# An embedding tower's interaction kernel: two sets of four PSUM banks, the second gram moved behind the first, four tables' ids loaded instead of spread by matmul

**Profiler page.** The page is one execution under the profiler, slowest core; times in us unless marked ns, Lnnn a source line. Parts: engine busy times, 40 slices in busy tenths (PEclk is TensorE's granted clock), DMA queues, the critical chain, the costliest instruction groups (busy, mean ns, idle before and its releaser), DMA issues.

```text
span 118.0 us, 2457 instructions
## 1 busy us (share of the span) xinstructions
PE 106.7 (90%) x937; PEld 85.4 (72%) x937; DVE 88.0 (75%) x171; ACT 81.7 (69%) x151; POOL 71.5 (61%) x72
## 2 busy tenths in 40 slices
PE   4999989999999999999997894959997999998971
PEld 3777767688778788885896782849885888986840
DVE  5589469969985999899998989990789505088421
ACT  4457799999975993699795989963789070386110
POOL 2877777878777787778777777767777400000000
PEclk9999999999999999999999999999999999999999
DMA  1689999999999999211122111212212200000000
GB/s 37 191 242 246 237 246 264 249 256 238 248 242 304 245 280 272 68 44 44 44 56 61 45 50 51 60 44 64 53 44 63 54 0 0 8 0 0 0 0 1
DMA packets 7963, 13.72 MB, mean 116 GB/s; under 512 B 2632, under 2 KB 4150, under 8 KB 7952
## 3 DMA queue, kind: packets, MB, share of 16 engines
q1 hardware_dynamic: 5904, 9.37, 31.7%
q0 software_dynamic: 2048, 4.20, 13.8%
HBM read 13.56 MB, written 0.00 MB: 115 GB/s over the span
## 4 chain that ended last, share of the span: by engine, by line
PE 60%; DVE 19%; SPq 6%; DMA 5%; issue 4%; ACT 4%; DVEq 0%; ACTq 0%
PE gram L434 10%; PE gram L395 8%; PE gram L390 8%; DVE dots L787 7%; DMA hot_rows<-in_tbl 5%; SPq L310 5%; PE turned L412 4%; PE layer L395 3%; PE h_turned L395 3%; PE layer L390 3%; PE h_turned L390 3%; DVE hot_lo L747 2%; PE layer L463 2%; PE layer L460 2%; PE layer L465 2%
## 5 line engine op out<-in xcount | busy, mean ns | idle before, releaser
L356 POOL DMA_INDIRECT rows<-in_tbl,ids_all x64 | 70.6, 1103 | 20.7 <-issue 19.2
L760 DVE TENSOR_SCALAR onehot<-hot_ids_all,row_no 125x1024 fp32r<-125x1024 f32 x41 | 28.6, 744 | 0.8 <-PE h_turned L395 0.7
L747 DVE TENSOR_TENSOR hot_lo<-hot_rows,hot_hi 125x1280 fp32r<-125x1280 f32 (+2 forms) x11 | 14.5, 1315 | 5.3 <-ACT hot_hi L595 5.3
L787 DVE COPY dots<-gram 32x160 f32<-32x160 f32 (+3 forms) x40 | 11.6, 290 | 8.0 <-PE gram L434 7.4
L595 ACT CAST hot_hi<-hot_rows 125x1280 fp32r<-125x1280 f32 (+2 forms) x11 | 12.6, 1142 | 3.3 <-DMA hot_rows<-in_tbl 3.3
L637 ACT COPY dots<-gram 32x160 f32<-32x160 f32 (+3 forms) x40 | 10.9, 274 | 3.6 <-PE gram L434 3.1
L412 PE MATMUL turned<-ident,rows 128*128 128x128 f32 x64 | 9.7, 276 | 2.4 <-DVE feat_even L775 1.8
L412 PEld LDWEIGHTS turned<-ident,rows 128*128 128x128 f32 x64 | 7.5, 140 | 5.1 <-issue 2.6
L390 PE MATMUL gram<-onehot,hot_hi 125*128 125x512 f32 x34 | 11.0, 404 | 0.0
L395 PE MATMUL gram<-onehot,hot_lo 125*128 125x512 f32 x34 | 10.6, 394 | 0.3 <-DVE hot_lo L747 0.3
L390 PE MATMUL layer<-onehot,hot_hi 125*128 125x512 f32 x24 | 10.5, 436 | 0.0
(11 more groups left out here) (123 smaller groups left out, 208.8 us busy)
## 6 DMA issues: line engine op xcount, KB each, us to landing
hot_rows<-in_tbl SPq DMA_DIRECT2D x16, 280.0 KB
w_dots<-in_w_strips SPq DMA_DIRECT2D x3, 512.0 KB, 9.5
rows<-in_tbl,ids_all POOLq DMA_INDIRECT x64, 2.6
hot_rows<-in_tbl SPq DMA_DIRECT2D x4, 168.0 KB
hot_rows<-in_tbl SPq DMA_DIRECT2D x16, 32.5 KB
w_dense<-in_W_top SPq DMA_DIRECT2D x2, 256.0 KB, 9.8
w_mid<-in_W_top SPq DMA_DIRECT2D x1, 512.0 KB, 11.9
dense_rows<-in_r_dense_features SPq DMA_DIRECT2D x1, 256.0 KB, 4.9
```

The lines of the kernel that those rows point to most:

```text
L356: pool.indirect_dma_start(rows[:, n % ROW_SLOTS, i, :], None, tables[f], bass.IndirectOffsetOnAxis(ap=ids_all[:, t, f:f + 1], axis=0)).the ...
L747: nc.vector.tensor_sub(hot_lo[q % 2][:, 0:pair, 0:blocks_of(q), :], hot_rows[0:HOT_P, q % RING, 0:pair, 0:blocks_of(q), :], hot_hi[q % 2][ ...
L760: nc.vector.tensor_scalar(onehot[0:HOT_P, n % ONES, 0:pair], hot_ids_all[:, first:first + pair, :], row_no[:, LAYOUTS.index(BLOCKS[p]), a ...
L787: last = nc.vector.tensor_copy(dots_block(s, r, SLOT, steps_of(r), banks), gram_block(s, SLOT, slice(LONE + r, FEATS, QUAD), banks))
```

**Starting point.**

| | us |
|---|---|
| median of 3 runs | 120.61 (120.31 to 120.78) |
| the profiled execution: time, span of its profile | 119.76, 118.0 |
| busy: TensorE (PE), DVE, ACT, GpSimd (POOL) | 106.7, 88.0, 81.7, 71.5 |
| PE busy from 0 to 60 us of the span | 57.9 of 60 |
| PE busy from 60 to 80, 80 to 100 and 100 to 118 us | 15.8 of 20, 19.3 of 20, 13.7 of 18 |
| DVE busy from 30 to 45, 45 to 55 and 55 to 60 us | 13.3 of 15, 9.7 of 10, 5.0 of 5 |
| POOL idle between gathers ("issue") | 19.2 |
| granted clock of TensorE | 0.99 to 1.00 in every stretch |

**Computes.**

```python
e = jnp.stack([tbl_0[ids[:, 0]], ..., tbl_25[ids[:, 25]]], axis=1)      # 512 x 26 x 128
combined = jnp.concatenate([r_dense_features[:, None, :], e], axis=1)    # 512 x 27 x 128
interactions = jnp.einsum('bnd,bmd->bnm', combined, combined)            # a gram for each sample
z = jnp.concatenate([r_dense_features, interactions[:, TRIU_I, TRIU_J]], axis=1)   # 351 dots a sample
h = jnp.concatenate([z, r_dense_features], axis=1)                       # 512 x 607
h = jnp.maximum(h @ W_top1 + b_top1, 0.0)                                # 512
h = jnp.maximum(h @ W_top2 + b_top2, 0.0)                                # 256
y = h @ W_top3                                                           # 512 x 1
```

**Change tried.**

- PSUM is divided into two sets of four banks. The gram of tile 0 is in the first set, those of tiles 1 to 3 in the second; transposes, the first layer and the transposed layer use the set that is free in their stage.
- On TensorE the gram of tile 1 comes right behind that of tile 0; first layers 0 and 1 follow, then the gram of tile 2. The halves of the first `spread` are gone. The transposes of tiles 2 and 3 have other places among them.
- Only the ids of the first three pairs of hot tables (six tables) are spread by matmul. Those of the last two pairs (chunks 7 to 10) come by one transfer to 125 partitions, as 16-bit integers, and the one-hot comparisons read them as such.
- ACT starts the first two transfers, the gathers' ids first; SP starts with the hot tables.
- The dense features arrive transposed, so TensorE does not turn them; ACT makes their high part from SBUF.
- The low parts of a chunk are made in two pieces, the first of two blocks.
- The low weights for the dots have a buffer of their own; four of six are made in the loop over the hot chunks (after chunks 7 to 10) and no more behind it.
- `feats` writes with the feature as the inner index in place of the sample.

```diff
-SPREAD_AFTER = {1: 2, 3: 3, 5: 4}
+SPREAD_PAIRS = 3
+SPREAD_AFTER = 1
+IDS_AFTER = 7
+SPREAD = sum(len(pair) for pair in HOT_PAIRS[:SPREAD_PAIRS])
+LOW_CUT = 2
-TURNS_IN = [{2: (2, 2), 4: (2, 3)}, {1: (3, 0), 3: (3, 1)}, {0: (3, 2), 4: (3, 3)}]
+TURNS_IN = [{}, {3: (2, 3)}, {1: (3, 2)}]
+TURN_H1_AFTER = 2
+W_LOW_AFTER = {7: [0], 8: [1], 9: [2], 10: [3]}
+HOT_EARLY = 9
...
+        late_ids_all = sb("late_ids_all", [HOT_P, HOT - SPREAD, BATCH], INT16)
...
-        turned = ps("turned", [P, 2, GROUP, P])
-        gram = ps("gram", [P, GRAM_BANKS, H1])
-        layer = ps("layer", [P, H1])
-        h1_turned = ps("h1_turned", [P, K2, P])
+        first_set = ps("first_set", [P, GRAM_BANKS, H1])
+        second_set = ps("second_set", [P, GRAM_BANKS, H1])
+        grams = [first_set, second_set, second_set, second_set]
+        def turned(t):
+            banks = second_set if t < 2 else first_set
+            return banks[:, 0:2, :].rearrange("p i (g b) -> p i g b", b=P)
+        layer = first_set[:, 2, :]
+        h1_turned = first_set[:, 3, :].rearrange("p (k b) -> p k b", b=P)
...
-            sp.dma_start(hot_ids_int, hot_ids[:, :]).then_inc(hot_ids_loaded, 16)
-            sp.dma_start(ids_all[:, :, :], ids.rearrange("(p t) f -> p t f", t=TILES)).then_inc(ids_loaded, 16)
             for q in range(len(CHUNKS)):
                 load_hot(q)
                 if q == DENSE_AFTER:
-                    sp.dma_start(dense_rows[:, :, :], dense.rearrange("(p t) d -> p t d", t=TILES)).then_inc(
-                        dense_loaded, 16)
+                    sp.dma_start(denseT[:, :, :], dense_cols.rearrange("d (t b) -> d t b", b=P)).then_inc(dense_loaded, 16)
+                if q == IDS_AFTER:
+                    sp.dma_start(late_ids_all[:, :, :].rearrange("p h b -> p (h b)"),
+                                 late_ids.rearrange("(o h) b -> o (h b)", o=1).broadcast_to(
+                                     [HOT_P, (HOT - SPREAD) * BATCH])).then_inc(late_ids_loaded, 16)
...
             dot_inputs(0)
             dot_banks(0, 0, GRAM_BANKS)
+            pe.wait_ge(hotT_ready, PAIRS)
+            dot_inputs(1)
+            dot_banks(1, 0, GRAM_BANKS)
+            pe.wait_ge(dots_vec, 1)
+            pe.wait_ge(dots_act, 1)
             turn(2, 0)
             turn(2, 1)
-            pe.wait_ge(hotT_ready, PAIRS)
             pe.wait_ge(dense_lo_ready, 1)
             pe.wait_ge(dsum_lo_ready, 1)
-            first_layer_dense(0)
-            dot_inputs(1)
-            pe.wait_ge(half_vec, 1)
-            pe.wait_ge(half_act, 1)
-            dot_banks(1, 0, GRAM_BANKS // 2)
-            pe.wait_ge(dots_vec, 1)
-            pe.wait_ge(dots_act, 1)
-            dot_banks(1, GRAM_BANKS // 2, GRAM_BANKS)
-            first_layer(0, dense_done=True)
+            first_layer(0)
+            turn(2, 2)
+            first_layer(1)
...
             dot_inputs(2)
-            dot_banks(2, 0, GRAM_BANKS // 2)
-            turn_h1(0)
-            dot_banks(2, GRAM_BANKS // 2, GRAM_BANKS)
-            first_layer(1)
+            dot_banks(2, 0, GRAM_BANKS)
             second_layer(0)
+            turn(3, 0)
+            turn(3, 1)
             first_layer(2)
             second_layer(1)
+            turn(3, 3)
             dot_inputs(3)
...
+            act.dma_start(ids_all[:, :, :], ids.rearrange("(p t) f -> p t f", t=TILES)).then_inc(ids_loaded, 16)
+            act.dma_start(hot_ids_int, hot_ids[:, :]).then_inc(hot_ids_loaded, 16)
             act.wait_ge(ident_ready, 1)
...
             for q in range(len(CHUNKS)):
-                hot_onehots(q, range(1))
-                hot_lower(q)
-                hot_onehots(q, range(1, vec_blocks(q)))
+                for n, (a, b) in enumerate(low_pieces(q)):
+                    hot_onehots(q, range(n, n + 1))
+                    hot_lower(q, a, b)
+                hot_onehots(q, range(len(low_pieces(q)), vec_blocks(q)))
...
+                for k in W_LOW_AFTER.get(q, []):
+                    w_lower(k)
...
-                nc.vector.tensor_copy(featT_by_feat[t % 2][:, at:at + GROUP], turned[:, 0, :, :]).then_inc(feat_vec, 1)
+                nc.vector.tensor_copy(featT[t % 2][:, :, at:at + GROUP], turned(t)[:, 0, :, :].rearrange("d g b -> d b g")
+                                      ).then_inc(feat_vec, 1)
...
-            spread_banks(slice(0, GRAM_BANKS // 2), 1).then_inc(half_vec, 1)
-            spread_banks(slice(GRAM_BANKS // 2, GRAM_BANKS), 2).then_inc(dots_vec, 1)
+            spread(0)
             dots_lower(0)
-            for k in range(W_EARLY, STEPS):
-                w_lower(k)
+            spread(1)
+            feats(2, 0)
+            dots_lower(1)
+            h1_copy(0)
```

More of the change, by code:

```diff
@@ L8 @@
 INT32 = mybir.dt.int32
+INT16 = mybir.dt.int16
 ALU = mybir.AluOpType
@@ L92, in used_to, with low_pieces, low_to @@
     return sum(blocks_of(i) for i in range(q)) + c
+def low_pieces(q):
+    ends = sorted({0, min(LOW_CUT, blocks_of(q)), blocks_of(q)})
+    return list(zip(ends, ends[1:]))
+def low_to(q, n=0):
+    return sum(len(low_pieces(i)) for i in range(q)) + n
 def vec_blocks(q):
@@ L133, in strip_rows, with build @@
     return out + [(u, v - 1, pair_row(u, v)) for v in range(1, LONE) for u in range(v)]
-def build(nc, ids, hot_ids, tables, dense, w1, w_strips, b1, w2, b2, w3, out):
+def build(nc, ids, hot_ids, late_ids, tables, dense_cols, w1, w_strips, b1, w2, b2, w3, out):
     ctx = ExitStack()
@@ L200, in build @@
         y_all = sb("y_all", [P, TILES])
-        turned = ps("turned", [P, 2, GROUP, P])
-        gram = ps("gram", [P, GRAM_BANKS, H1])
-        layer = ps("layer", [P, H1])
-        h1_turned = ps("h1_turned", [P, K2, P])
[L206 to L212, removed]
+        first_set = ps("first_set", [P, GRAM_BANKS, H1])
[6 more added lines that the diff above has]
+        h1_turned = first_set[:, 3, :].rearrange("p (k b) -> p k b", b=P)
+        layer2 = first_set[:, 3, 0:H2]
+        hot_sum = [[second_set[:, 2, :], second_set[:, 3, :]], [first_set[:, 2, :], first_set[:, 3, :]]]
+        ids_spread = [first_set[0:HOT_P, 0:2, :], second_set[0:HOT_P, 0:2, :]]
         spare_y = sb("spare_y", [P, 1])
-        last_turned = [gram[:, k, 0:P] for k in range(K2)]
-        last_layer2 = layer[:, 0:H2]
+        last_halves = [first_set[:, h, 0:H1 // 2] for h in range(2)]
+        last_turned = [second_set[:, k, 0:P] for k in range(K2)]
+        last_layer2 = first_set[:, 2, 0:H2]
         ids_loaded = sem("ids_loaded")
@@ L221, in build @@
         ids_spread_done = sem("ids_spread_done")
-        ids_copied = [sem(f"ids_copied_{p}") for p in range(PAIRS)]
+        ids_copied = [sem(f"ids_copied_{p}") for p in range(SPREAD_PAIRS)]
+        late_ids_loaded = sem("late_ids_loaded")
         dense_loaded = sem("dense_loaded")
@@ L284, in build, with gram_block, dots_block, ids_there @@
         featT_by_feat = [f.rearrange("d b n -> d n b") for f in featT]
-        def gram_block(s, rows, slots, banks=slice(0, GRAM_BANKS)):
-            return gram[SLOT * s:SLOT * s + rows, banks, 0:PER_BANK * PAIR * FEATS].rearrange(
+        def gram_block(t, s, rows, slots):
+            return grams[t][SLOT * s:SLOT * s + rows, :, 0:PER_BANK * PAIR * FEATS].rearrange(
                 "n a (g v m) -> n v m a g", v=PAIR, m=FEATS)[:, s % PAIR, slots]
-        def dots_block(s, r, rows, steps, banks=slice(0, GRAM_BANKS)):
+        def dots_block(s, r, rows, steps):
             first = HALF * (s // PAIR)
             return dots[SLOT * r:SLOT * r + rows, 0:steps, first + s % PAIR:first + HALF:PAIR].rearrange(
-                "n k (a g) -> n k a g", a=GRAM_BANKS)[:, :, banks]
+                "n k (a g) -> n k a g", a=GRAM_BANKS)
+        def ids_there(engine, p):
+            if p < SPREAD_PAIRS:
+                engine.wait_ge(ids_copied[p], 2 if p == 0 else 1)
+            else:
+                engine.wait_ge(late_ids_loaded, 16)
+        def ids_of(p):
+            at, end = slot(HOT_PAIRS[p][0]), slot(HOT_PAIRS[p][-1]) + 1
+            if p < SPREAD_PAIRS:
+                return hot_ids_all[:, at:end, :]
+            return late_ids_all[:, at - SPREAD:end - SPREAD, :]
         block = ctx.enter_context(nc.Block())
@@ L366, in spread_ids @@
             def spread_ids(p):
[L368 to L369 removed]
+                if p == 2:
+                    pe.wait_ge(ids_copied[0], 2)
                 for h, f in enumerate(HOT_PAIRS[p]):
@@ L391, in hot @@
                                          start=a + c == 0, stop=False)
-                    if c == 0:
-                        pe.wait_ge(lo_ready, q + 1)
+                    for n, (first, end) in enumerate(low_pieces(q)):
+                        if c == first:
+                            pe.wait_ge(lo_ready, low_to(q, n + 1))
                     for h in range(pair):
@@ L405, in turn @@
                 if j % 2 == 1:
[L406 to L409, removed]
+                    if (t, j) != (0, 1):
```

(83 more changed lines are left out.)

81 lines of the change are left out of this document (31 added, 50 removed).

**Estimate beforehand.** It took TensorE to bound the kernel until the first gram and the gathers to bound it near the end. The fourth gram at 96.7 instead of 98.84 us, with 19 us behind it unchanged, took 2.1 off 120.6: 118.5 us, between 116.9 and 120.0.

**Outcome.** Slower: a run takes 4.8% more time than it did.

The changed kernel takes 126.65 us (median of 4 runs) against 120.69 us for the kernel before (median of 4 runs, too): 1.0479 times as long, 95% interval 1.0401 to 1.0557. Its profiled execution took 126.56 us, with a span of 124.8. Single executions of one kernel scatter by up to 7 us; a ratio here compares only the executions within about 1.5% of the fastest of their kernel, and the medians of all executions stand beside it in the experiments.

A forecast was written before the change was run, and what follows sets the result against it.

The forecast's parts named there:

- the new order of grams and first layers: First to third gram on TensorE: first layer 1 and third gram end near 83 us, against 88.7 before; some five microseconds ahead.
- The copying-out of tile 0's dots: Between first and third gram, TensorE idles about four microseconds while dots are copied out; the second gram was to hide it.
- the 19 us behind the start of the fourth gram: From the fourth gram's start to the kernel's end: claimed to stay 19 us.
- the stage of the hot tables: Before the first gram: four id matmuls and the dense transposes go, about 1.8 us less TensorE work.
- what eats up the lead near the end: Tile 3's transposes wait for its last two gathered groups, near 90.5 and 95.5 us; most of five microseconds lost again.
- The way to a slower kernel that the forecast named: DVE's hot loop: four more low weights, 16-bit one-hots at 1.05 us not 0.74; some 6 us later, about 121.8; slower 0.12.
- the forecast 96.7: Fourth gram's start: near 96.7 us in place of 98.84, with ids perhaps 0.4 us sooner and less behind the last transpose.

**Why the prediction was wrong.**

The forecast was 118.5 us, 2% faster. Measured were 126.65 us, 4.8% slower.

- **Right: the new order of grams and first layers puts TensorE about five microseconds ahead.** From the start of the first gram to the point where the third gram, that of tile 2, and first layer 1 are both done it took 29.35 us before and 24.70 after, 4.65 less. The copying-out of tile 0's dots does hide behind the second gram. Also right: the 19 us behind the start of the fourth gram stay (19.16, then 18.94).
- **Wrong, and the main cause: the stage of the hot tables was to end sooner, by the 1.8 us of TensorE's work that the change takes away, and ended 5.95 us later** (first gram at 65.28 instead of 59.33 us). The forecast took four id matmuls and the dense transposes off TensorE and left out what replaces the id matmuls: one transfer of 500 KB, to 125 partitions, on the queue that also carries the weight strips. The first weight strip then landed 13.8 us after its issue instead of at most 11.7, and ACT, whose program makes that strip's high part ahead of the next chunk's, stood 4.9 us; TensorE ran dry. Three runs show it, each with one edit: with the same transfer in parts of 112 and 13 partitions the first gram came at 60.83 us (1.0008 times the kernel before), with the same transfer to 128 partitions at 60.04 us (1.0188 times), and with the strip left late but ACT's work on it one chunk later at 60.72 us (0.9962 times). The third shows that the delay acts through ACT's order; the first two, that it comes from how 125 rows are laid over the DMA engines, not from the bytes. The Trainium skill, "DMA: Bandwidth & Descriptors", section on why a DMA increments its semaphore by 16, says that a copy uses the largest number of engines up to 16 that divides the slowest dimension of both of its sides. Worked out from that, an estimate, it is 5 for 125, 16 for 112 and for 128, and 13 for 13. The runs agree with it, and so do the packets on SP's queue: 5870 with one transfer to 125, 24 more in two parts, and 14 more, 3 of them rows, with 128, which fits 5 engines for 125 if each engine adds one packet to a transfer.
- **Wrong in the same step: TensorE was taken for what ends this stage.** Even with the late ids in two parts the first gram comes at 60.83 us, 1.5 us later than before. In that run DVE is busy for all of the 20 us from 40 to 60 us, TensorE for 18.73, and the chain of waits runs through DVE from 36.89 to 56.88 us; before, it ran through TensorE from 30.00 to 49.61 us. Three of the four low weights that the change moved into DVE's loop stand in that stretch and move it by 0.60 us each, 1.8 us. That is about what the way from ACT's high part of chunk 7 to the first gram grew by (23.57 us before, 25.24 in that run). This is read from the rows; no run takes the low weights out of the loop again.
- **Wrong: what eats up the lead near the end.** The forecast said that the last two groups of gathered rows set the transposes of tile 3, at 90.5 and 95.5 us. The gathers began 0.48 us later than before, where the forecast had 0.4 sooner, and yet ended 3.2 us sooner, at 89.82 us; TensorE waited for something else: the transpose in first layer 2 needs a buffer that DVE's first feature copy of tile 3 frees, and the new order has that copy behind the low dots and a last layer. That cost 2.3 us of standing, and then a matmul came every 0.43 instead of 0.23 us (granted clock 0.57 from 97 to 101 us). With the copy moved up by two entries the way from the end of the third gram to the fourth took 11.93 us instead of 15.88, and the kernel 1.0304 times the kernel before instead of 1.0479. The forecast counted TensorE's work and the gathers there, and never set DVE's list against it. The 11.93 us are still 1.8 more than the 10.16 before: the dots of tile 2 are now copied out and split in the open, 3.83 us behind the third gram, and two groups of transposes of tile 3 moved into this stretch. So of the 4.65 us gained ahead of it some 2.9 are a gain of the whole.
- **The way to a slower kernel that the forecast named: half right.** One-hots on 16-bit ids were to be slower; they took 755 ns against 753. That DVE with four low weights more would hold the hot stage holds for some 1.5 us of its lateness; the larger part is ACT's wait, during which DVE itself stood nearly idle (0.54 of the 6 us from 36 to 42).
- **With both losses mended**, the transfer in two parts and the copy moved up, the kernel takes 0.975 times the time before (0.965 to 0.985; 118.55 against 120.28 us in the medians). That this median is close to the forecast of 118.5 us is luck: in that run's trace the first gram comes 2.3 us later than before and not sooner, and the fourth at 98.33 us, not at the forecast 96.7.
- **Open:** how long the first strip takes varies between runs even with two transfers (9.6, 10.5 and 12.1 us), and the first gram with it (60.83, 61.66 and 62.36 us); why is not known. Letting SP start the first two transfers again brought the first chunk's products forward by 1.2 us, but that run had the slowest of these strips, so what the start is worth is not shown either.

**What to carry to other kernels.**

When work moves from an engine to a transfer, ask which other transfers lie behind it on the same queue, how its rows divide over the DMA engines, and which engine has a wait for one of them in the middle of its list: a load that nobody needs yet stops everything if it stands ahead of work that is due. When an order is changed on one engine, set the lists of the others against it at the same places; here one small copy two entries too low cost 4 us. When work is taken off the busiest engine, ask which engine sets the stage then. And a stop of TensorE can cost more than itself: behind the stop of 2.3 us the matmuls ran at the lower clock, and mending it gained 3.95 us. Behind the stop in the hot stage, where DVE set the pace, the lower clock shows no cost at the first gram: from chunk 7's high part on it took 25.10 us, and 25.24 in the run in two parts, where the granted clock stayed at 1.00 in this stretch.

**What the runs showed of the hardware.**

- Behind one broadcast of 500 KB to 125 partitions the first strip took 13.8, 15.0 and 16.6 us to land, in three runs; behind the same in two parts 9.6, 10.5 and 12.1 us, and behind one to 128 partitions 9.6 us.
- The feature copies out of PSUM (128x512) became shorter with the feature as the inner index of the write: about 1.10 to 0.68 us on DVE and 1.12 to 0.61 us on ACT. No run changes this alone.
- The longest gather on GpSimd fell from 2.08 to 1.43 us, and their sum from 70.6 to 67.0 us, with no edit to the gathers; what shortened them was not tried.
- Where ACT starts two transfers first, its table load begins at 1.79 us instead of 0.73, and the gathers' ids, though first in line, let the first gather start at 3.66 us instead of 3.18.
